# First image's load ahead of the late bias rows, setup work moved between engines, and another stage order

### What is the reference?

```python
h = tok(x, W, b, pos_emb)                        # 121 patches of 4*13*13 -> 192
h = concatenate([h, txt], axis=1)                # 249 tokens
h = h + attn(layernorm(h), w_qkv, ...)           # 12 heads, fq_act rounds q, k, v, scores, output
h = h + ffn(layernorm(h), gate_w, Wu, bu, Wg, bg, Wd, bd, sWu, ...)
# in ffn: softmax router, best 4 of 8 groups, best 4 of their experts, weights w_full
up  = silu(einsum('td,edh->teh', xt, Wu) + bu)
gt  = einsum('td,edh->teh', xt, Wg) + bg
y   = einsum('teh,ehd->td', up * gt * w_full[:, :, None], Wd) + w_full @ bd
y   = y + (silu(xt @ sWu + sbu) * (xt @ sWg + sbg)) @ sWd + sbd
```

### What was edited?

Four things. SyncE issues the load of the first image and text (now functions `load_image`, `load_text`) ahead of the late bias rows. GpSimd clears `img`, `h` and `UGB` after the identities, not before. VectorE does the bias parts and the constants before the rounding of the attention weights, not after, and no longer rounds UG blocks 1 and 2; ScalarE rounds all of UG and UGB, between the token moves and the other moves. TensorE's wait for the late rows and the UG blocks goes to the first mmU and mmG, and its wait for VectorE's whole setup is dropped. Besides, ORDER is another list: the same stages, another order, and another point at which a step begins (its first entry is `r_score` at shift -4, where before it was `vq` at -2).

```diff
         ORDER = [
-            ("vq", -2, -1), ("outq", -3, 2), ("outcast", -3, 2), ("grow", -2, 0), ("quant", -2, 4),
-            ("project", -3, -1), ("prq", -3, -1), ("score", -2, 5), ("share", -2, 1), ("sum", -2, 2),
...
-            ("v", -1, -1), ("gate", -3, 2), ("silu", -3, 3), ("outcast", -2, 1), ("expo", -1, 2),
-            ("sum", -1, 1), ("low", -1, 0), ("alpha", -1, 1), ("mmG", -3, 3),
+            ("r_score", -4, -1), ("low", -3, 4), ("mmG", -5, 7), ("r_biased", -4, -1), ("weigh", -3, 3),
+            ("qkq", -2, 5), ("turnp", -3, 3), ("alpha", -3, 5), ("conv", -2, 2), ("r_pairs", -4, -1),
...
+            ("score", -2, 2), ("down", -5, 7), ("value", -3, 4), ("quant", -2, 2), ("quot", -2, 0),
+            ("mmU", -4, 0), ("top", -2, 2), ("peak", -2, 1), ("r_top", -4, -1), ("below", -2, 1),
...
+            ("mmU", -4, 8), ("qk", -1, 5), ("quant", -1, 0),
         ]
...
+            sp.wait_ge(s_gsetup, 4)
+            load_image(0)
+            load_text(0)
             sp.wait_ge(s_bparts, 1)
             for s in range(SPLIT):
                 for e in range(E1):
                     load(ld_late, UGB[REST + s:REST + s + 1, e, :, :], b_parts[e:e + 1, s, :, :])
-            sp.wait_ge(s_gsetup, 1)
...
-                    if stage == "imgload":
+                    if stage == "imgload" and i:
                         hold(emb, i)
...
+                        load_image(i)
...
-            for a in (qk_bias, w_rows, p_rows, bd_rows, img, h[0], h[1]):
+            for a in (qk_bias, w_rows, p_rows, bd_rows):
...
-            for a in (identf, ident, ident16, tokW_cols, p_int, v_add, p_add, GW, UGB):
+            for a in (tokW_cols, identf, ident, ident16, p_int, v_add, p_add, GW):
...
+            for a in (img, h[0], h[1], UGB):
+                nc_.memset(a[:], 0.0)
...
-            for n in range(PSETUP):
+            def move(n):
                 act.wait_ge(s_psetup, n + 1)
...
-            act.wait_ge(ld_f0, 16 * 5)
-            sc_.activation(UG[:, 0], ug_rows[0][:], ACT.Copy, scale=LIFT).then_inc(s_asetup, 1)
-            act.wait_ge(ld_f1, 16 * 10)
+
+            for n in range(TOK_JOBS):
+                move(n)
+            for b, (signal, n) in enumerate(((ld_f0, 5), (ld_f1, 10), (ld_f2, 5))):
+                act.wait_ge(signal, 16 * n)
+                sc_.activation(UG[:, b], ug_rows[b][:], ACT.Copy, scale=LIFT).then_inc(s_ug, 1)
             act.wait_ge(s_gsetup, 4)
-            sc_.activation(UGB[0:REST], ug_rows[1][0:REST], ACT.Copy, scale=LIFT).then_inc(s_asetup, 1)
+            sc_.activation(UGB[0:REST], ug_rows[1][0:REST], ACT.Copy, scale=LIFT).then_inc(s_ug, 1)
+            for n in range(TOK_JOBS, PSETUP):
+                move(n)
...
-            dve.wait_ge(ld_qkv, 16 * (3 * PER + 8))
-            link(ve.reciprocal(w_rscale[:], w_scale[:]))
...
             dve.wait_ge(ld_bias, 16 * 4)
             rest = b_rows
...
+            dve.wait_ge(ld_qkv, 16 * (3 * PER + 8))
+            link(ve.reciprocal(w_rscale[:], w_scale[:]))
...
                 dve.wait_ge(signal, 16 * n)
-                link(ts(UG[:, b], ug_rows[b][:], LIFT, None, ALU.mult))
+                dve.wait_ge(s_ug, 1 + b)
...
-            pe.wait_ge(s_asetup, PSETUP + 2)
-            pe.wait_ge(s_vsetup, VSETUP)
-            pe.wait_ge(s_gsetup, 7)
-            pe.wait_ge(ld_late, 16 * E1 * SPLIT)
+            pe.wait_ge(s_asetup, PSETUP)
+            pe.wait_ge(s_gsetup, 8)
...
+                        if k == 0 and i == 0:
+                            pe.wait_ge(ld_late, 16 * E1 * SPLIT)
+                            pe.wait_ge(s_ug, 4)
```

More of the change, by code:

```diff
@@ L227, in fused_layer @@
         s_vsetup, s_psetup, s_asetup, s_gsetup = (sem(f"s_{n}setup") for n in "vpag")
-        s_bparts = sem("s_bparts")
+        s_bparts, s_ug = sem("s_bparts"), sem("s_ug")
         tick_g, tick_s, tick_v = sem("tick_g"), sem("tick_s"), sem("tick_v")
@@ L259, in cc @@
             return cst[0:rows, n:n + 1]
-        V_TOK, V_QKV, VSETUP = 4, 20, 104
+        V_TOK, V_QKV, VSETUP = 4, 85, 102
         RT = 22
@@ L304, in fused_layer @@
         ORDER = [
-            ("vq", -2, -1), ("outq", -3, 2), ("outcast", -3, 2), ("grow", -2, 0), ("quant", -2, 4),
-            ("project", -3, -1), ("prq", -3, -1), ("score", -2, 5), ("share", -2, 1), ("sum", -2, 2),
-            ("pick", -4, 1), ("alpha", -2, 2), ("vconv", -2, -1), ("residual", -3, -1), ("weigh", -2, 0),
-            ("stats2", -3, -1), ("below", -2, 3), ("embed", -1, -1), ("quot", -2, 3), ("mean2", -3, -1),
-            ("top", -2, 4), ("u", -2, 3), ("txtload", -1, -1), ("quant", -2, 5), ("act", -4, 1),
@@ L310, in fused_layer @@
[L310 to L349, removed]
@@ L350, in fused_layer @@
-            ("mmG", -3, 2), ("copyw", -3, -1), ("peak", -1, 3), ("turnp", -2, 5), ("store", -5, -1),
-            ("qzload", -1, 2), ("value", -2, 4), ("silu", -3, 2), ("square", -1, 2), ("mmU", -3, 3),
-            ("power", -1, 2), ("expo", -1, 1), ("copyp", -2, 5), ("score", -1, 4), ("value", -2, 5),
-            ("v", -1, -1), ("gate", -3, 2), ("silu", -3, 3), ("outcast", -2, 1), ("expo", -1, 2),
-            ("sum", -1, 1), ("low", -1, 0), ("alpha", -1, 1), ("mmG", -3, 3),
+            ("r_score", -4, -1), ("low", -3, 4), ("mmG", -5, 7), ("r_biased", -4, -1), ("weigh", -3, 3),
@@ new lines, in fused_layer @@
+            ("qkq", -2, 5), ("turnp", -3, 3), ("alpha", -3, 5), ("conv", -2, 2), ("r_pairs", -4, -1),
+            ("down", -5, 5), ("top", -2, 0), ("act", -5, 6), ("gate", -5, 7), ("grow", -3, 4),
+            ("r_top_pairs", -4, -1), ("peak", -2, 0), ("score", -2, 1), ("share", -3, 5), ("silu", -5, 8),
+            ("copyp", -3, 3), ("value", -3, 2), ("pick", -5, 7), ("outcast", -3, 0), ("quant", -2, 1),
+            ("below", -2, 0), ("mmG", -5, 8), ("weigh", -3, 4), ("value", -3, 3), ("low", -3, 5),
@@ new lines, in fused_layer @@
+            ("act", -5, 7), ("grow", -3, 5), ("top", -2, 1), ("turnp", -3, 4), ("down", -5, 6),
+            ("r_take_pairs", -4, -1), ("gate", -5, 8), ("r_penalty", -4, -1), ("weigh", -3, 5), ("pick", -5, 8),
+            ("outq", -3, 1), ("r_masked", -4, -1), ("act", -5, 8), ("copyp", -3, 4), ("outcast", -3, 1),
+            ("score", -2, 2), ("down", -5, 7), ("value", -3, 4), ("quant", -2, 2), ("quot", -2, 0),
+            ("mmU", -4, 0), ("top", -2, 2), ("peak", -2, 1), ("r_top", -4, -1), ("below", -2, 1),
@@ new lines, in fused_layer @@
+            ("turnp", -3, 5), ("power", -2, 0), ("score", -2, 3), ("down", -5, 8), ("r_take", -4, -1),
+            ("quot", -2, 1), ("mmG", -4, 0), ("copyp", -3, 5), ("value", -3, 5), ("result", -5, -1),
+            ("power", -2, 1), ("quant", -2, 3), ("outq", -3, 2), ("qzload", -2, 2), ("v", -2, -1),
+            ("silu", -4, 0), ("vq", -2, -1), ("u", -2, 0), ("outcast", -3, 2), ("r_weight", -4, -1),
+            ("project", -3, -1), ("peak", -2, 2), ("square", -2, 0), ("top", -2, 3), ("prq", -3, -1),
@@ new lines, in fused_layer @@
+            ("vconv", -2, -1), ("below", -2, 2), ("mmU", -4, 1), ("silu", -4, 1), ("peak", -2, 3),
+            ("gate", -4, 0), ("residual", -3, -1), ("u", -2, 1), ("expo", -2, 0), ("quot", -2, 2),
+            ("square", -2, 1), ("stats2", -3, -1), ("mean2", -3, -1), ("expo", -2, 1), ("below", -2, 3),
+            ("embed", -1, -1), ("embed_h", -1, -1), ("score", -2, 4), ("mmG", -4, 1), ("sum", -2, 0),
+            ("down", -4, 0), ("r_part0", -4, -1), ("sum", -2, 1), ("r_rest", -4, -1), ("alpha", -2, 0),
@@ new lines, in fused_layer @@
+            ("alpha", -2, 1), ("r_part1", -4, -1), ("r_part2", -4, -1), ("quant", -2, 4), ("spread2", -3, -1),
+            ("norm2", -3, -1), ("share", -2, 0), ("score", -2, 5), ("chosen", -4, -1), ("txtload", -1, -1),
+            ("top", -2, 4), ("copyw", -4, -1), ("mmU", -4, 2), ("quant", -2, 5), ("split2", -3, -1),
+            ("silu", -4, 2), ("peak", -2, 4), ("share", -2, 1), ("gate", -4, 1), ("pick", -4, 1),
+            ("stats", -1, -1), ("mmG", -4, 2), ("u", -2, 2), ("power", -2, 2), ("mean", -1, -1),
@@ new lines, in fused_layer @@
+            ("spread", -1, -1), ("turn2", -3, 0), ("copy2", -3, 0), ("mmU", -4, 3), ("square", -2, 2),
+            ("store", -5, -1), ("act", -4, 1), ("turn2", -3, 1), ("quot", -2, 3), ("copy2", -3, 1),
+            ("pick", -4, 2), ("down", -4, 1), ("gate", -4, 2), ("silu", -4, 3), ("low", -2, 0),
+            ("norm", -1, -1), ("low", -2, 1), ("top", -2, 5), ("route", -3, -1), ("split", -1, -1),
+            ("act", -4, 2), ("logit", -3, -1), ("lmax", -3, -1), ("expo", -2, 2), ("u", -2, 3), ("turn", -1, 0),
@@ new lines, in fused_layer @@
+            ("power", -2, 3), ("mmG", -4, 3), ("below", -2, 4), ("copy", -1, 0), ("below_max", -3, -1),
+            ("peak", -2, 5), ("square", -2, 3), ("sum", -2, 2), ("quot", -2, 4), ("gate", -4, 3),
+            ("turn", -1, 1), ("alpha", -2, 2), ("grow", -2, 0), ("expo", -2, 3), ("copy", -1, 1),
```

(73 more changed lines are left out.)

### What did one profiled run look like?

One profiled execution on the slowest core, in us unless ns is written; L12 is line 12 of the kernel. 1 busy time (PEld: TensorE's weight loads), 2 busy tenths in 40 slices (PEclk: granted clock), 3 DMA queues, 4 the chain that ended last, 5 costly groups with the idle time before them and its releaser, 6 DMA issues. The chain is left out here.

```text
span 3580.2 us, 98075 instructions
## 1 busy us (share of the span) xinstructions
PE 3401.8 (95%) x30764; PEld 2894.2 (81%) x30764; DVE 3420.2 (96%) x10281; ACT 3164.2 (88%) x6226; POOL 873.5 (24%) x1646
## 2 busy tenths in 40 slices
PE   0589999999999999999999999999999999999999
PEld 0368888888888888888888888888888888888888
DVE  5589999999999999999999999999999999999995
ACT  1689999999999999999999999999999999999992
POOL 3122222222222222222222222222222221222220
PEclk9889999999999999999999999999999999999999
DMA  5000000000100100010000010011000000001000
GB/s 122 20 14 23 25 19 22 25 22 19 26 25 16 26 25 16 25 25 18 22 25 21 20 25 24 17 26 25 16 25 25 17 24 25 20 21 25 22 13 8
DMA packets 157124, 85.77 MB, mean 24 GB/s; under 512 B 51452, under 2 KB 154371, under 8 KB 156611
## 3 DMA queue, kind: packets, MB, share of 16 engines
q1 hardware_dynamic: 153692, 78.82, 8.9%
q10 hardware_dynamic: 2918, 0.67, 0.1%
HBM read 54.89 MB, written 12.24 MB: 19 GB/s over the span
## 5 line engine op out<-in xcount | busy, mean ns | idle before, releaser
L1165 PE MATMUL pU<-x2T,UG 128*128 128x250 f16 x8704 | 1226.9, 270 | 0.1
L1165 PEld LDWEIGHTS pU<-x2T,UG 128*128 128x128 f16 x8704 | 818.3, 97 | 118.5 <-DVE work L1006 0.8
L1191 PE MATMUL pY<-WD,work 128*128 128x192 f32 (+1 forms) x4352 | 812.1, 329 | 0.1
L1191 PEld LDWEIGHTS pY<-WD,work 128*128 128x128 f32 (+1 forms) x4352 | 690.8, 187 | 8.5 <-DVE work L1011 0.5
L945 DVE SCALAR_TENSOR_TENSOR work<-work,cst 128x249 f32<-128x249 f32 (+1 forms) x1536 | 669.7, 491 | 11.6 <-issue 7.0
L607 ACT ACTIVATE work<-work,alpha 128x249 f32<-128x249 f32 (+1 forms) x1536 | 646.1, 502 | 1.3 <-DVE alpha L957 0.9
L591 ACT ACTIVATE work<-a,room 128x249 bf16<-128x249 int8 (+1 forms) x1536 | 644.2, 502 | 0.2 <-POOL room L505 0.2
L1165 PE MATMUL pU<-x2T,UGB 67*128 67x250 f16 x2176 | 592.4, 272 | 0.0
L616 ACT ACTIVATE passing<-pX,cst 128x512 int16<-128x512 int16 (+3 forms) x768 | 477.4, 681 | 4.7 <-PE pX L1117 4.7
L925 DVE TENSOR_REDUCE rmax<-a 128x4 f32<-128x996 int8 (+1 forms) x384 | 451.9, 1177 | 25.0 <-ACT a L582 24.7
L966 DVE SCALAR_TENSOR_TENSOR work<-work 128x996 bf16<-128x996 bf16 (+1 forms) x384 | 453.6, 1181 | 0.0
(11 more groups left out here) (209 smaller groups left out, 5356.8 us busy)
## 6 DMA issues: line engine op xcount, KB each, us to landing
img<-in_x_dram SPq DMA_DIRECT2D x896, 23.5 KB
img<-in_x_dram SPq DMA_DIRECT2D x768, 21.4 KB
qz<-qb SPq DMA_DIRECT2D x768, 15.6 KB, 1.8
h<-in_txt_dram SPq DMA_DIRECT2D x64, 96.0 KB, 1.9
out_dram<-yout SPq DMA_DIRECT2D x64, 96.0 KB
out_dram<-yout SPq DMA_DIRECT2D x64, 90.8 KB
WD<-in_L_ffn_Wd_dram SPq DMA_DIRECT2D x1, 1536.0 KB, 7.9
work<-in_L_ffn_Wu_dram SPq DMA_DIRECT2D x2, 512.0 KB, 7.5
```

The lines of the kernel that those rows point to most:

```text
L1165: a = mm(pU[:, s, q * EVEN:(q + 1) * EVEN], weights, x2T[i % 2][0:w, m, 0:EVEN], start=m == 0, stop=m == BLOCKS - 1)
L1191: a = mm(pY[0:n, t * 256:t * 256 + D], (act_[k % 2] if k else up[0])[:, c:c + n], WD[:, e, :], start=k == 0 and t == 0, stop=e == E - 1, s ...
```

### What were the times without the change?

| what | value |
|---|---|
| median of 3 runs | 3578.61 us |
| profiled execution: its time, its span | 3582.08 us, 3580.2 us |
| TensorE (PE) busy | 3401.8 us, 95% |
| VectorE (DVE) busy | 3420.2 us, 96% |
| ScalarE (ACT) busy | 3164.2 us, 88% |
| GpSimd (POOL) busy | 873.5 us, 24% |

### What was expected?

The prediction took VectorE and TensorE together to bound the steady state. From 3578.6 us it took 22 for the start and 4 for the steady state, added 4 for the tail: about 3556 us, 8 times in 10 between 3538 and 3574.

### Did it help?

Change in run time: -1.7%.

The changed kernel takes 3518.55 us (median of 4 runs, 3517.43 to 3519.34) against 3578.82 us for the kernel before on the same chip: a ratio of 0.983, 95% interval 0.9813 to 0.9847, or 60 us less. Its profiled execution took 3518.62 us, with a span of 3516.8 us.

What follows compares the result with a forecast made beforehand.

Steps and rivals of the forecast that it cites:

- A new order removes no operation, so it can win back at most some 0.6%: Steady state: VectorE busy 994 and TensorE 991 of 1,000 us, so reordering wins at most about 20 us.
- 4 us allowed for it: Steady state: the gain entered in the sum for the new stage order, 4 us.
- The loss that was feared: Steady state: both engines idle another 0.55 us in each of 64 steps, 35 us, giving about 3592 us; slower: chance 0.07.
- The rival explanation: Score-move experiment, steady state: TensorE's qz wait is the loss; removing it saves 0.47 us per step, about 3550 us; no chance given.
- 22 us sooner: Setup: qz copies wait for the bias rows and start near 85.5 us, 22 us sooner than before.
- The first embed was to come near 57 us: Setup: image loads issued before the bias rows, ScalarE's moves done near 57 us, so the first embed comes 31 us sooner.
- The predicted start of the queries' copies: Setup: the queue issues bias rows from 53 to 85.5 us, so the qz copies start near 85.5.
- The tail grows by 4 us: End of run, TensorE alone loaded: experts run about a quarter step further behind attention, lengthening the tail; 4 us taken off.

### Why was the prediction wrong: the step got shorter?

The main cause of the measured 60 us is the stage order in the steady state, not the setup: with the order changed alone the kernel took 3529.42 us against 3580.96, 51.5 us less, and its images came 52.16 us apart instead of 52.93. With the setup changed alone it took 3555.57 us, 25.4 us less, with the images 52.87 us apart.

**"A new order removes no operation, so it can win back at most some 0.6%", and 4 us allowed for it: this step failed.** It read VectorE's 994 busy of 1,000 us as a fixed amount of work, so that only the idle rest could be won. But busy time held collisions: some of VectorE's instructions were longer where they ran beside GpSimd's casts (conversions between number formats): 330 instead of 180 ns for one router sum, 358 instead of 139 for another, 0.63 instead of 0.47 us for a quarter of an exponential. In the new order the two router sums run beside no cast, and VectorE's busy time per step is 51.65 instead of 52.60 us; an estimate from mean times and counts puts 0.36 of these 0.95 us on the router sums, and 0.34 on the exponentials and a group of int16 instructions. The step falls by 0.71 us, from 52.93 to 52.23: TensorE's idle time in it from 0.47 to 0.07 us, and its busy time, which is modelled, from 52.46 to 52.15. Between the first and the last result that is 41.2 us where 4 had been allowed. The loss that was feared, both engines idle for another 0.55 us in each step, did not come: VectorE's idle time grew from 0.34 to 0.58 us, TensorE's fell.

That GpSimd's casts cost VectorE time, and the kernel too, was shown in the old order: with the casts cut to a few columns and nothing moved, VectorE's busy time fell by 0.90 us per step and the kernel took 39.7 us less (3541.83 against 3581.52). With the casts of queries and keys left whole, so that the queries reached TensorE no sooner, it still took 21.6 us less. Both runs also took away a wait of TensorE's weight loads for GpSimd (4.6 us of 1,000 in the kernel before), as the new order does, so a part of their gain can be this shorter chain. The Trainium skill, SBUF — State Buffer, section Who interferes with whom, says that VectorE and GpSimd share one pair of ports, taken for a whole instruction, and that a VectorE instruction with two inputs in SBUF contends with a GpSimd instruction that reads SBUF. The trace agrees: the two-input router sum took 330 ns beside a cast and 180 ns without. The same section lets a reduction go free. The trace agrees: of VectorE's maxima over the scores, which are reductions, half run beside GpSimd in the kernel before and most in the changed one, and they took 1,177 and 1,179 ns on average.

**The rival explanation, that TensorE's wait for the copies of the queries (qz) was the loss,** is not the whole of it: that wait was 8.8 us of 1,000, 0.47 us of each step, and the step fell by 0.71. The new order does remove it. With only the score moved behind the copies' landing it was gone too (0.2 us of 1,000), but a wait of 9.3 us for ScalarE took its place, and the kernel took 24.4 us more. Nor was VectorE the only limit: with 0.40 us less to do in a step the step lost 0.18 us. So neither engine alone set the step before. In the changed kernel TensorE, busy 998 of 1,000 us by its modelled times, looks like the one that limits; no run tests that.

**"22 us sooner" for the setup: right for the setup alone, not with the new order.** The first embed was to come near 57 us, behind ScalarE's last weight move, and came at 54.90, behind that move. The predicted start of the queries' copies behind the bias rows, 85.5 us, was 85.40 us with the setup changed alone. But the new order lists the second image's 26 loads, 9.2 us, ahead of the copies, which then start at 94.46 us, 13.4 us sooner than before instead of 22. The prediction had followed the queue through the bias rows and had not read what the new list puts next. That the first result came 22.1 us sooner all the same is luck: with the order alone, and the setup as it was, it already came 8.1 us sooner. On top of the new order the setup brings about 10 us.

**"The tail grows by 4 us": about right.** From the last embed to the last result it took 162.4 instead of 156.6 us, 5.8 us more, and 162.4 us with the order changed alone too, so it belongs to the order.

What stays open: how the 0.71 us divide between fewer collisions and stages that find their inputs ready. The run without GpSimd's casts reaches 0.57 us, but it also halves TensorE's wait for the queries, removes the one of its weight loads, and frees the exponentials, most of whose loss the new order leaves. Keeping the casts' length while taking away only the collision was not tried.

### What carries over to other kernels?

A busy share of 99% is no floor: before taking it for one, compare the shortest and the median time of one instruction on one shape, and look at what GpSimd does beside the long ones. A static order repeats each collision in every step, so 0.15 us of one becomes up to 10 us over 64 images; and the kernel need not get all of it back: here, of 0.40 us taken off VectorE's work in a step, the step lost 0.18. And when a queue is reordered, read on to the next entry behind the piece that was moved: the time won is handed to whatever stands there.

### What did the runs show of the hardware that was not expected?

GpSimd slows VectorE in the setup far more than in the steps. In the kernel before, eight roundings of 128x192 f32 to int8 run beside GpSimd's selects on `pick`. Rows of its timeline:

```profile
22.75 6.64 POOL L474 TENSOR_SCALAR_AFFINE_SELECT pick<-pick 96x2176 bf16<-96x2176 bf16 x3
...
24.63 6.65 DVE L692 TENSOR_SCALAR work<-work,w_rscale 128x192 int8<-128x192 f32 x8
```

and the same roundings in the changed kernel, with GpSimd done:

```profile
42.68 2.81 DVE L784 TENSOR_SCALAR work<-work,w_rscale 128x192 int8<-128x192 f32 x8
```

6.65 against 2.81 us for the same work. The loss is in two of the eight, which started just behind the start of a select and took 2.22 us each, about as long as a select (2.12 us); the others took 0.32 to 0.35. The rows of their durations (minimum, median, maximum ns), before and changed:

```profile
L692 DVE TENSOR_SCALAR work<-work,w_rscale x8: 319/320/2226, 24.6 to 31.0; 128x192 int8<-128x192 f32 x8
L784 DVE TENSOR_SCALAR work<-work,w_rscale x8: 319/320/321, 42.7 to 45.2; 128x192 int8<-128x192 f32 x8
```

It goes the other way too. GpSimd's cast to vb takes 1,190 ns on average in the kernel before, where it starts beside a long two-input instruction of VectorE, and 513 ns in the changed kernel, where it starts beside a maximum. First the kernel before:

```profile
1561.90 1.18 DVE L966 SCALAR_TENSOR_TENSOR work<-work 128x996 bf16<-128x996 bf16 x1
...
1562.27 1.19 POOL L499 TENSOR_SCALAR vb<-v 128x384 bf16<-128x384 int8 x1 [0.52 <-DVE v L920]
```

and the changed kernel:

```profile
1517.23 1.18 DVE L942 TENSOR_REDUCE rmax<-a 121x4 f32<-121x996 int8 x1
...
1517.51 0.51 POOL L510 TENSOR_SCALAR vb<-v 128x384 bf16<-128x384 int8 x1
```
